# Eight-head attention with gated value experts: where the softmax sums are added and divided, and the order of the work ahead of the loop

### Which function is being tuned?

```
ws = sigmoid(xn @ Ws) kept for the best 2 of 5 experts per token and head, else 0
mo = 1 for the best 2 of 5 by xn @ Wd, else 0
v[h]  = sum_e ws[h, e] * (xn @ Wv[e])            # 64 wide
p[h]  = softmax(q[h] @ k[h].T / 8)               # q = xn @ Wq, k = xn @ Wk, 1024 x 1024 per batch
o[h]  = p[h] @ v[h]
x    += sum_h sum_e mo[h, e] * (o[h] @ Wo[e])
```

### What was edited?

**Sums.** `add` adds the two steps of a group into one of four buffers `total` (4 additions a unit, each independent of the others). TensorE sums what the four hold: `sums(u, 0)` in k = 2 of the unit and `sums(u - 1, 1)` in k = 0 of the next; each makes four products with 32 columns of ones, one for each head and group, in the four column groups of TensorE, and both accumulate in one bank of `out_ps`. **Quotient.** ScalarE copies the undivided output (`outputs`) and the sums (`sums`) to SBUF. `turn` turns the output and multiplies the sums by a 128 x 2 matrix `select`, which adds the two column groups of each head and turns them; VectorE inverts 128 x 8 numbers and multiplies the turned output (`divide`), which replaces ScalarE's `turned`. `out_ps` now has one bank for the values, so the first `values` of a unit wait for `outputs`. **GpSimd.** `build` takes both heads at once (9 operations of 128 x 1024 per f in place of 18 of 128 x 512); the low parts, but for the first f, go to VectorE (odd units, k = 0 and 1). **Prologue.** The gates' products have the weights stationary and 512 tokens moving, and are turned; the weights for the values are loaded last; the 16 experts' products come after the first projections, 8 of them between the row products; row products alternate between two banks until the loop; of the second choice (`mo`) half comes before the first group and half in the second group of the loop.

```diff
-    PIECES = [(t, cols) for cols in (slice(0, 2 * G), slice(2 * G, 2 * G + VX)) for t in range(NT)]
+    TOKENS = NMM // P
...
         if k == 0 and u > 0:
-            out.append(("sums", u - 1))
+            out.append(("sums", u - 1, 1))
...
+        if k == 2:
+            out.append(("sums", u, 0))
...
-                def sums(u):
-                    j = fill("sums", u)
-                    pe.wait_ge(added, (C - 1) * (u + 1))
-                    for h in range(2):
-                        last = nc.tensor.matmul(st_ps[native(h), j, 0, :], S.ones[:, 0:DH], total[:, u % 2, h, :],
+                def sums(u, s):
+                    g = u * PER + 2 * s
+                    pe.wait_ge(added, g + 2)
+                    if s == 0 and u >= 1:
+                        pe.wait_ge(sums_evac, u)
+                    for i in range(2):
+                        for h in range(2):
+                            at = (h * 2 + i) * 32
+                            last = nc.tensor.matmul(out_ps[at:at + 32, SUMS, :], S.ones[:, 0:32], total[:, (g + i) % 4, h, :],
+                                                    start=(s == 0), stop=(s == 1))
+                    last.then_inc(summed, 1)
+
+                def turn(u):
+                    j = fill("turn", u)
+                    pe.wait_ge(out_evac, u + 1)
+                    pe.wait_ge(sums_evac, u + 1)
+                    for t in range(TH):
+                        nc.tensor.transpose(st_ps[:, j, 0, t * P:(t + 1) * P], outT[:, t * P:(t + 1) * P], S.ident[:])
+                    for t in range(TH):
+                        last = nc.tensor.matmul(st_ps[:, j, 1, t * 2:t * 2 + 2], sumsT[:, t * P:(t + 1) * P], select[:, :],
                                                 start=True, stop=True)
...
+                def outputs(u):
+                    act.wait_ge(pv, C * (u + 1))
+                    if u >= 1:
+                        act.wait_ge(slot_done, slot["turn", u - 1] + 1)
+                    nc.scalar.activation(outT[:, :], out_ps[:, VALUES, :], ACT.Copy).then_inc(out_evac, 1)
+
+                def sums(u):
+                    act.wait_ge(summed, 2 * (u + 1))
...
+                    nc.scalar.activation(sumsT[:, :], out_ps[:, SUMS, :], ACT.Copy).then_inc(sums_evac, 1)
...
+                def add(g):
+                    for p in (2 * g, 2 * g + 1):
+                        emptied(dve, "scores", p)
+                    if g >= 4:
+                        dve.wait_ge(summed, (g - 4) // 2 + 1)
+                    nc.vector.tensor_tensor(total[:, g % 4, :, :], probs[:, 2 * g % RING, :, :], probs[:, (2 * g + 1) % RING, :, :],
+                                            ALU.add).then_inc(added, 1)
+
+                def divide(u):
+                    j = filled(dve, "turn", u)
+                    nc.vector.reciprocal(recip[:, :, :], st_ps[:, j, 1, 0:2 * TH].rearrange("p (t h) -> p t h", h=2)).then_inc(inverted, 1)
+                    dve.wait_ge(inverted, u + 1)
...
+                    nc.vector.tensor_tensor(o[:, u % 2, :, :, :], st_ps[:, j, 0, :].rearrange("p (t h d) -> p t h d", t=TH, h=2),
+                                            recip[:, :, :].unsqueeze(3).to_broadcast([P, TH, 2, DH]), ALU.mult)\
+                        .then_inc(slot_empty[j], 1)
...
+                choose(1, range(1))
                 for g in range(GROUPS):
...
+                    add(g)
+                    if g == 1:
+                        choose(1, range(1, 2))
...
+                    if k == 1 and u > 0:
+                        divide(u - 1)
+                    if n == 1 and k < 2 and f + 1 < F:
+                        low_part(f + 1, (K, Q)[k])
...
+                        op = nc.gpsimd.tensor_tensor(vtmp[:, :, :, :] if e else vf,
+                                                     gxv[:, tiles, e, :].unsqueeze(2).to_broadcast([P, TB, 2, DH]),
+                                                     wvv[:, tiles, pr * 2:pr * 2 + 2, e].unsqueeze(3).to_broadcast([P, TB, 2, DH]), ALU.mult)
```

More of the change, by code:

```diff
@@ L838, in layouts, with route @@
     return a
-def route(nc, step, g, work, rank, groups, experts, k):
+def route(nc, step, g, work, rank, groups, experts, k, choices=None):
     ranked, masks, peak = work
@@ L929, in l0_ffn @@
         for label in extras(g):
-            use(*label)
-    use("sums", U - 1), use("turn", U - 1)
+            if label[0] != "sums":
+                use(*label)
+    use("turn", U - 1)
     def native(h):
@@ L1063, in scores @@
                     for h in range(2):
-                        last = nc.tensor.matmul(st_ps[:, j, h, :], one[native(h), :], less[native(h), f % 2, half(n)],
+                        last = nc.tensor.matmul(st_ps[:, j, h, :], one[native(h), :], less[native(h), u % 2, :],
                                                 start=False, stop=True)
@@ L1158, in maxima @@
                         act.wait_ge(less_set, 1)
+                    if u >= 2:
+                        act.wait_ge(slot_done, slot["scores", (u - 1) * C - 1] + 1)
                     for h in range(2):
-                        last = nc.scalar.activation(less[h * DH:h * DH + 1, f % 2, half(n)], st_ps[0:1, j, h, :], ACT.Copy, scale=-1.0)
+                        last = nc.scalar.activation(less[h * DH:h * DH + 1, u % 2, :], st_ps[0:1, j, h, :], ACT.Copy, scale=-1.0)
                     last.then_inc(slot_empty[j], 1)
@@ new lines, in sums, with experts @@
+                def sums(u):
+                    act.wait_ge(summed, 2 * (u + 1))
+                    if u >= 1:
+                        act.wait_ge(slot_done, slot["turn", u - 1] + 1)
+                    nc.scalar.activation(sumsT[:, :], out_ps[:, SUMS, :], ACT.Copy).then_inc(sums_evac, 1)
+                def experts(t, bank):
+                    act.wait_ge(gx_done, t + 1)
+                    nc.scalar.activation(gx[:, t, :], bank[:, 0:VX], ACT.Copy).then_inc(gx_evac, 1)
+                for i in range(NT // TOKENS):
+                    act.wait_ge(logit_done, i + 1)
+                    nc.scalar.activation(logitsT[0:2 * G, i, :], st_ps[0:2 * G, i // 2, i % 2, :], ACT.Copy).then_inc(logit_evac, 1)
@@ L1189, in _ @@
                     high_part(0, i)
+                for t in range(TB):
+                    experts(t, out_ps[:, t % 2, :])
+                for r in range(ROWS):
+                    experts(TB + r, st_ps[:, r % 4 // 2, r % 2, :])
                 maxima(0)
```

249 lines of the change are left out of this document (126 added, 123 removed).

### What did one profiled run look like?

The page is one execution under the profiler, slowest core; times in us unless marked ns, Lnnn a source line. Parts: engine busy times, 40 slices in busy tenths (PEclk is TensorE's granted clock), DMA queues, the critical chain, the costliest instruction groups (busy, mean ns, idle before and its releaser), DMA issues. The chain is left out here.

```text
span 2391.6 us, 28095 instructions
## 1 busy us (share of the span) xinstructions
PE 1811.8 (76%) x9136; PEld 1153.4 (48%) x9137; DVE 1255.6 (53%) x1798; ACT 804.9 (34%) x1276; POOL 754.0 (32%) x554
## 2 busy tenths in 40 slices
PE   2656788888887589687719993995599797858990
PEld 1515434433333467535506762773344343857880
DVE  5575689998888567546422224554433343531002
ACT  4046333333333345465403333453010121611220
POOL 2210467899887120000001103100121442602215
PEclk9566799999999789899659996997799899558995
DMA  3000000000000000020181111006344685944433
GB/s 109 1 0 31 0 1 1 1 1 1 1 1 1 19 2 1 1 60 8 39 312 31 31 27 59 1 2 235 149 175 175 242 291 199 381 168 151 148 124 110
DMA packets 96932, 196.66 MB, mean 82 GB/s; under 512 B 19014, under 2 KB 59168, under 8 KB 96576
## 3 DMA queue, kind: packets, MB, share of 16 engines
q1 hardware_dynamic: 68704, 121.49, 13.7%
q0 software_dynamic: 21984, 73.55, 10.0%
q10 hardware_dynamic: 6144, 0.31, 0.2%
HBM read 131.61 MB, written 63.70 MB: 82 GB/s over the span
## 5 line engine op out<-in xcount | busy, mean ns | idle before, releaser
L1250 DVE TENSOR_TENSOR total_l0nb<-total_l0nb,probs_l0nb 128x1024 f32<-128x1024 f32 x96 | 187.8, 1957 | 0.8
L1229 DVE TENSOR_REDUCE peak_l0nb<-aux_ps_l0nb 128x2 f32<-128x1024 f32 x128 | 155.6, 1215 | 56.4 <-PE aux_ps_l0nb L1033 56.4
L1169 ACT ACTIVATE probs_l0nb<-st_ps_l0nb 128x1024 f32<-128x1024 f32 x128 | 125.3, 1023 | 167.1 <-PE st_ps_l0nb L1064 167.1
L1077 PE MATMUL out_ps_l0nb<-probs_l0nb,v_l0nb 128*64 128x512 f32 x512 | 144.4, 656 | 17.7 <-issue 17.7
L2678 PE MATMUL y_ps_l_up<-w_up_l3w,xT_l_up 128*128 x312 | 144.1, 606 | 6.8 <-issue 5.3
L2678 PE MATMUL y_ps_l_gate<-w_gate_l3n,xT_l_gate 128*128 x312 | 142.4, 600 | 0.4 <-issue 0.4
L2678 PE MATMUL y_ps_l_down<-w_down_l3n,xT_l_down 128*128 x624 | 142.6, 382 | 0.0
L2353 POOL DMA_INDIRECT xb_l_gate<-xn_scratch,tokengate_l3w x39 | 37.1, 951 | 295.4 <-issue 204.2
L2678 PEld LDWEIGHTS y_ps_l_down<-w_down_l3n,xT_l_down 128*128 128x128 f32 x624 | 116.9, 192 | 14.5
L2353 POOL DMA_INDIRECT xb_l2nb<-xn_scratch,token_l2n x23 | 22.0, 957 | 279.3 <-issue 152.3
L1033 PE MATMUL aux_ps_l0nb<-hi_l0nb 64*128 64x512 f32 x256 | 66.5, 516 | 50.9 <-DVE peak_l0nb L1229 47.1
(11 more groups left out here) (562 smaller groups left out, 4122.1 us busy)
## 6 DMA issues: line engine op xcount, KB each, us to landing
l_y_gate<-yb_l_gate SPq DMA_DIRECT2D x39, 512.0 KB, 3.2
l_y_up<-yb_l_up SPq DMA_DIRECT2D x39, 512.0 KB, 3.9
w_l2n<-L_ffn_w_dram SPq DMA_DIRECT2D x16, 1024.0 KB, 11.3
w_gate_l3n<-L_w_gateT_dram SPq DMA_DIRECT2D x8, 1024.0 KB, 11.9
w_up_l3w<-L_w_upT_dram SPq DMA_DIRECT2D x8, 1024.0 KB, 18.9
l_inter<-w_gate_l3n SPq DMA_DIRECT2D x16, 512.0 KB, 6.4
w_down_l3n<-L_w_downT_dram SPq DMA_DIRECT2D x8, 1024.0 KB, 10.6
l_y_down<-yb_l_down SPq DMA_DIRECT2D x39, 128.0 KB, 1.7
```

Of the source, the lines that this page charges most:

```text
L1077: last = nc.tensor.matmul(out_ps[native(h), n, :], v[:, f % 2, c, h, :], probs[:, p % RING, h, :], start=(c == 0), stop=(c == C - 1))
L1169: nc.scalar.activation(probs[:, p % RING, :, :], st_ps[:, j, :, :], ACT.Exp, scale=DH ** -0.5)\
L1229: nc.vector.tensor_reduce(peak2[:, u % 2, r // 2, r % 2, :], aux_ps[:, :, :], AX.X, ALU.max).then_inc(aux_empty, 1)
L1250: nc.vector.tensor_tensor(total[:, u % 2, :, :], before, probs[:, p % RING, :, :], ALU.add).then_inc(added, 1)
```

### What were the times without the change?

| | |
|---|---|
| median of 3 runs | 2388.42 us (2386.03 to 2391.05) |
| profiled execution, its own time | 2393.35 us |
| its span | 2391.6 us |
| granted TensorE clock, mean of the span | 0.846 |
| busy: PE, DVE, ACT, POOL | 76%, 53%, 34%, 32% of the span |

### What happened to the run time?

Faster: a run takes 3.3% less time than it did.

The changed kernel takes 2309.2 us (median of 4 runs, 2308.5 to 2311.3), the kernel before beside it 2387.5 (4 runs, 2386.0 to 2391.1): ratio 0.9671, 95% interval 0.9655 to 0.9688, 78.3 us or 3.3% faster. The forecast was 2323, its range 2290 to 2352. The profiled execution took 2309.66 us, its span is 2307.9, before 2391.6.

A forecast was written before the change was run, and what follows sets the result against it. VectorE, later joined by GpSimd, was taken to bound the loop. Prologue 8.9, minus 0.2, loop 36.6 and end 19.6 sum to 65 us less, median 2388.4 to 2323 us, range 2290 to 2352.

The forecast's parts named there:

- What bounds the kernel: In the loop, VectorE sets the pace at 58.1 us of work a pair; GpSimd joins from the third pair of heads.
- Prologue, 8.9 less: Ahead of the loop, 20 us gained, but VectorE's second choice delays early groups; group 2 starts at 303.3, before 312.19.
- Odd unit, 26.1 us: Loop units without a projection: groups of 6.6, 7.8, 6.6 and 5.1 us sum to 26.1, before 27.7.
- one low part more, 2.4 + 2.1 + 2.1: Odd unit's k=0: VectorE's two reductions, an addition and a low part follow one another, 6.6 us.
- Even unit, 30.3: Loop units with a projection: groups of 9.0, 9.4, 6.8 and 5.1 us sum to 30.3, before 31.1.
- An addition, 2.1 us: On VectorE, an operation with two SBUF operands costs 2.1 us, including waiting for GpSimd's running operation.
- The mean rest: Average remainder of GpSimd's running operation that a VectorE addition waits for: 0.75 us before, 0.85 after the change.
- additions hardly wait: Rival in the loop: additions find GpSimd in its gaps, 1.21 us for 2.1; kernel 2296 us, chance 13%.
- Column groups, 0.86 a set: TensorE's 32-column ones products run four column groups at once, 0.86 us a set of four, otherwise 1.72.
- GpSimd: In the loop, values of 1024 take 1.91 and 2.34 us, GpSimd needs 50 us a pair, and its lateness goes.
- End, 19.6 less: The last two units and the part's end take 51.0 us, before 70.6: 19.6 us less.
- TensorE is next: After the change, TensorE becomes the next bound, setting three of the four groups with extras in an even unit.

The follow-up runs named there:

- noprod_before: The kernel before, without the score product of the keys' low part with the queries' high part: 2380.5 us, ratio 0.9975.
- adds7_recip: The changed kernel with seven dependent additions and one 64-column ones set a unit, plus an unused 128x512 reciprocal ahead of each division: 2401.6 us.
- choose_shadow: The changed kernel with the second choice of experts queued behind the second reductions of groups 0 and 1: 2307.2 us.
- low_even: choose_shadow with the low parts moved from groups 0 and 1 of odd units to groups 1 and 2 of even units: 2305.7 us.
- sums64: The changed kernel with its eight ones products at 64 columns, so only the two heads stand side by side: 2329.9 us.
- lowpool: The changed kernel with the low parts back on GpSimd, ahead of its values at the start of each even unit: 2324.4 us.
- noprod_after: The changed kernel without the score product of the keys' low part with the queries' high part: 2308.2 us.
- build18: The changed kernel with values built one head at a time, 18 GpSimd operations of 512 elements a pair for 9 of 1024: 2301.0 us.
- recip: The changed kernel with one unused 128x512 reciprocal on VectorE ahead of each division: 2358.4 us.

### Why the prediction held, and where it missed

- **What bounds the kernel.** Right in part. TensorE alone did not set the pace before (`noprod_before` wins 7 us of 2387), and the old form of VectorE's work costs 92 us in the changed kernel (`adds7_recip`), more than the whole change won. That VectorE alone set the pace before is argued from its busy time and not tested, and 20.6 of the loop's 52.6 us come from the three even units in which TensorE waited for GpSimd.
- **Prologue, 8.9 less.** Right, 9.2. The choice stands ahead of the first reductions as forecast, and `choose_shadow` shows that its place hardly matters.
- **Odd unit, 26.1 us: mis-sized.** It is 24.1 (23.5 to 24.5). Seven of them make 13.9 of the 16 us that the loop saved beyond the forecast. Two groups carry it: k=0 with 5.5 for 6.6 and k=1 with 6.6 for 7.8. I added the low part's 2.1 us to a VectorE chain in which each operation follows the last. But the next group's row product waits only for the second reduction, and the low part lies beside it and beside TensorE's values. In `low_even` k=0 keeps its 5.5 us without a low part, so TensorE's own work sets it (5.3 in the forecast), and k=1 falls to 5.9. Of the 4.2 us that I put down for the two low parts 1.3 a unit show. Their sizes were off as well: 2.25 us in k=0 (but for the first), 1.22 in k=1. The term that failed is "one low part more, 2.4 + 2.1 + 2.1", and its like in the 7.8 of k=1.
- **Even unit, 30.3.** 29.5 late and 30.8 early; 2.1 us over six. k=0, k=1 and k=2 came within 0.3 us, k=3 is 4.5 for 5.1.
- **An addition, 2.1 us: mis-sized.** The mean is 1.72, below even the old 1.96. The median is 1.24 us and the longest 3.95 (the tile view), so half of the additions waited next to nothing. The mean rest takes it that an addition starts anywhere in GpSimd's period. GpSimd's busy share does not explain the difference: from 480 to 540 us it is 54.4 of 60, as high as the 50 of 56 in the forecast, and the additions from 480 to 660 us still have a mean of 1.71. The starts are what the mean had wrong: of the 52 additions from 313 to 662 us 15 start within 0.1 us of the end of GpSimd's running operation, as this one of the changed kernel's timeline, and 6 while none runs; GpSimd then waits for the addition, 3.84 us for 2.9.

```profile
543.46 3.11 POOL L1409 TENSOR_TENSOR ytmp_l0nb<-o_l0nb,mo_l0nb 128x1280 f32<-128x1280 f32 x1 [0.18 <-POOL v_l0nb L1391]
546.51 1.21 DVE L1317 TENSOR_TENSOR total_l0nb<-probs_l0nb 128x1024 f32<-128x1024 f32 x1
546.64 3.84 POOL L1417 TENSOR_TENSOR y_l0n<-y_l0n,ytmp_l0nb 128x1280 f32<-128x1280 f32 x1
```

What brings the two queues into step was not tested. The rival *additions hardly wait* (2296) thus came half true: 2309 lies midway between it and the forecast, and of its four groups the odd k=0 and the late even k=3 fell to TensorE's length.
- **Column groups, 0.86 a set.** Right: sets have a pitch of 1.0 us with the change of mode, `sums64` pays 20.7 us for the second passes. By the Trainium skill, "TensorEngine Tiling (Array Packing)", Key Properties, a change of mode drains TensorE; the trace agrees, at 0.13 to 0.14 us each.
- **GpSimd.** Right: values of 1.93 and 2.34 us alone, gave 1.91 and 2.34. With waiting they take 2.13 and 2.97. Its lateness went. `lowpool` brings it back: units 8, 10 and 12 are 18 us longer in sum, the odd units shorter, and the kernel 15 us slower.
- **End, 19.6 less.** Right, 18.8.
- **TensorE is next.** Only half right. It sets the even units' first two groups for the most part (0.25 of 0.46 us left out show there); in the other six of a pair the row chain of VectorE is about level with it (`noprod_after`).
- **The clock.** I gave the loop no term for it, as group lengths were taken at full clock. Before, the loop's windows have 0.91 to 0.98, and the changed kernel's 1.00. In the k=0 of unit 8 before, 1.8 us are the clock's, and units 10 and 12 have the same pause; how many of the 52.6 us come through the clock in all was not separated.

### What carries over to other kernels?

When two chains are level, leaving work out on one gives next to nothing and adding it costs most of its length: test a bound from both sides before calling it one. Price an operation on a shared queue by what stands right behind it and who waits for that; if the next consumer was released before it, it is partly free, and if it makes a later operation meet a long one of the engine that shares its operand's memory, it is dearer than its length. On the engine that is not the bound, many short operations can be better than few long ones, as `build18` shows.

### What did the runs show of the hardware?

- A pause of TensorE costs more than its length: after 0.88 us of work in 3, the granted clock fell to 0.80 and 0.63 for the next 6 us, and four value products took 1.97 us for 1.08. In `recip` this was 1.6 of the 7.2 us by which 3.3 us of reciprocal lengthened an odd unit.
- A reciprocal takes 3.35 us for 128x512 and 0.21 for 128x8.
- GpSimd's operations of 512 elements take 1.39 us in the mean against 2.13 and 2.97 for 1024: twice as many cost 21 us more of GpSimd (698.4 for 677.1 busy on the pages) and 6 less of VectorE's additions, and the kernel was faster.
- Ones products of 32 columns in four column groups, eight in all, take 1.0 us where four of 64 columns in two take 0.99; eight of 64 columns take 1.89 (`sums64`).
